# Norm blocks over x held on chip, ACT as the normalising engine, and value rows from f32r parts

**Profile.** The page is one execution under the profiler, slowest core; times in us unless marked ns, Lnnn a source line. Parts: engine busy times, 40 slices in busy tenths (PEclk is TensorE's granted clock), DMA queues, the critical chain, the costliest instruction groups (busy, mean ns, idle before and its releaser), DMA issues. The chain is left out here.

```text
span 1357.7 us, 24722 instructions
## 1 busy us (share of the span) xinstructions
PE 1229.6 (91%) x7334; PEld 721.3 (53%) x7334; DVE 1045.5 (77%) x1366; ACT 762.6 (56%) x1398; POOL 527.3 (39%) x536
## 2 busy tenths in 40 slices
PE   5687489999999999999999999998899999999997
PEld 4564333333333333333333333325698998899887
DVE  6889988888888889888888888803577567557753
ACT  4555307777777878777877787762423223322320
POOL 4232266666676677500000000002534544455353
PEclk9999859999999999999999999967999999999999
DMA  6345741222222222210111011005724433542422
GB/s 188 108 113 203 246 110 52 78 83 67 78 78 74 81 66 75 71 56 24 44 44 55 24 46 42 1 1 176 237 47 115 98 58 106 125 91 56 110 32 32
DMA packets 99475, 115.12 MB, mean 85 GB/s; under 512 B 23505, under 2 KB 71388, under 8 KB 99424
## 3 DMA queue, kind: packets, MB, share of 16 engines
q1 hardware_dynamic: 76336, 92.86, 22.3%
q0 software_dynamic: 23088, 21.66, 8.7%
HBM read 67.00 MB, written 68.44 MB: 100 GB/s over the span
## 5 line engine op out<-in xcount | busy, mean ns | idle before, releaser
L1139 DVE TENSOR_REDUCE mx<-psum 128x1 f32<-128x1024 f32 x512 | 606.4, 1220 | 72.0 <-PE psum L989 70.8
L1119 ACT ACTIVATE pt<-psum 128x512 f32<-128x512 f32 x1024 | 536.0, 602 | 140.8 <-PE psum L976 138.4
L989 PE MATMUL psum<-kst,qst 48*128 48x512 f32 x1024 | 404.3, 476 | 16.0 <-DVE mx L1139 14.3
L976 PE MATMUL psum<-qst,kst 50*128 50x512 f32 x1024 | 387.1, 457 | 33.4 <-ACT pt L1119 18.6
L976 PEld LDWEIGHTS psum<-qst,kst 50*128 50x128 f32 x1024 | 171.0, 188 | 327.9 <-ACT pt L1119 296.4
L947 POOL DMA_INDIRECT slot_rows<-stage,where x256 | 251.2, 981 | 101.5 <-issue 68.9
L1004 PE MATMUL psum<-pt,vgr 128*17 128x512 f32 x2048 | 277.2, 614 | 0.7 <-ACT pt L1119 0.7
L989 PEld LDWEIGHTS psum<-kst,qst 48*128 48x128 f32 x1024 | 170.9, 190 | 49.1 <-DVE mx L1139 36.1
L1321 POOL COPY turn<-heads 128x256 f32 (+1 forms) x32 | 18.2, 579 | 375.3 <-PEq L1402 357.4
L1445 PE MATMUL psum<-w_high,h_high 128*128 128x256 f32 x512 | 145.0, 283 | 0.0
L1445 PE MATMUL psum<-w_high,h_low 128*128 128x256 f32 x512 | 144.2, 282 | 0.0
(11 more groups left out here) (144 smaller groups left out, 1273.9 us busy)
## 6 DMA issues: line engine op xcount, KB each, us to landing
w<-in_W SPq DMA_DIRECT2D x16, 1024.0 KB, 7.4
qst<-q_parts SPq DMA_DIRECT2D x192, 64.0 KB
kst<-k_parts SPq DMA_DIRECT2D x192, 64.0 KB
rows<-slot_rows SPq DMA_DIRECT2D x8, 1060.0 KB, 5.6
q_parts<-parts SPq DMA_DIRECT2D x16, 512.0 KB, 3.0
k_parts<-parts SPq DMA_DIRECT2D x16, 512.0 KB, 2.8
vgr<-values SPq DMA_DIRECT2D x16, 272.0 KB, 2.5
stage<-xrow POOLq DMA_DIRECT2D x32, 132.5 KB, 2.5
```

Of the source, the lines that this page charges most:

```text
L976: pe.matmul(ps[:, TB + BANK[("tile", u * HG + n)], :], kst[rows, par, j % HP, kt // 4, kt % 4 * P:(kt % 4 + 1) * P], qst[rows, par, half, ...
L989: last = pe.matmul(ps[:, SB + 2 * (slot_of(s) % 2) + half, :], qst[rows, par, qt // 4, j % HP, qt % 4 * P:(qt % 4 + 1) * P], kst[rows, par ...
L1119: act.activation(pt[:, u % 2, j, :], ps[:, TB + BANK[("tile", u * HG + n)], :], ACT.Exp, scale=SCALE).then_inc(exp_done, 1)
L1139: dve.tensor_reduce(mx[:, qt // 4, j, qt % 4:qt % 4 + 1], ps[:, SB + 2 * (slot_of(s) % 2):SB + 2 * (slot_of(s) % 2) + 2, :] .rearrange("p ...
```

**Old kernel.**

- time, median of 3 runs: 1351.57 us (1350.98 to 1361.72)
- the profiled execution's own time: 1359.35 us
- its span: 1357.7 us
- PE / DVE / ACT / Pool busy: 91% / 77% / 56% / 39% of the span
- norm blocks and first projections, 0 to 80 us: PE busy 50.7, DVE 59.0, ACT 39.1, Pool 33.4 us

**Reference program.**

```python
x = L0_attn_x                                   # (4, 1024, 256), f32
xn = _layernorm(x, axis=-1)                     # (x - mean) / sqrt(var + 1e-5)
# attention on xn: 16 heads of 16, rotary q and k
q, k, v = split(xn @ Wq + bq), split(xn @ Wk + bk), split(xn @ Wv + bv)
q, k = _rope(q), _rope(k)
weights = softmax(q @ k.T / sqrt(256))
attn = merge(weights @ v) @ Wo + bo
# experts on xn: each of 8 experts takes its 1024 best tokens
scores = softmax(xn @ Wr)                       # (4096, 8)
G, idx = top_k(scores.T, 1024)
h = gelu(xn[idx] @ W1 + b1)
moe = zeros.at[idx].add(G * (h @ W2 + b2))
out = x + attn + moe
```

**Modification.** x_all holds all of x in SBUF, in space on the right side that the stacks of the attention use later, so all loads of x are issued at the start. DVE makes statistics, the reciprocal root and a shift of -mean/std, for groups of one or two blocks; ACT normalises by Identity with scale and bias. PE takes two transposed blocks ahead and multiplies value rows as three f32r products (high x high, high x low, low x high) in place of one f32 product. The softmax of the router is one batch over all tokens, its second half between rotary products on DVE. The fills of kst move between the blocks on Pool, and values has another order in SBUF.

```diff
+        with ExitStack() as rows:
+            x_all = rows.enter_context(nc.sbuf_tensor("x_all", [P, NBLK, BT, D], F32, side="right"))
...
-        self.values = sb("values", [P, GROUPS, QT, HG, DH + 1])
+        self.values = sb("values", [P, B, QT, H, DH + 1])
...
-    def load_values(self, sp, g, par):
-        sp.dma_start(self.vgr[:, par, :, :, :].rearrange("p t h d -> p (t h d)"),
-                     self.values[:, g, :, :, :].rearrange("p o t h d -> p (o t h d)")).then_inc(self.values_in[par], 16)
+    def load_values(self, sp, b, hg, par):
+        sp.dma_start(self.vgr[:, par, :, :, :].rearrange("p t h d -> p t (h d)"),
+                     self.values[:, b, :, hg * HG:(hg + 1) * HG, :].rearrange("p o t h d -> p (o t) (h d)"))\
+            .then_inc(self.values_in[par], 16)
...
-    xin = sb("xin", [P, 2, BT, D])
-    xn = sb("xn", [P, 2, BT, D])
+    XB = 4
+    xn = sb("xn", [P, XB, BT, D])
...
-    wvr = sb("wvr", [P, KC, D + E])
+    wvr = xn[:, XB - 1, :, :].rearrange("p t d -> p (t d)")[:, 0:KC * (D + E)].rearrange("p (k d) -> p k d", k=KC)
+    wvh = sb("wvr_high", [P, KC, D + E], F32R)
+    wvl = sb("wvr_low", [P, KC, D + E], F32R)
...
+    logits = probt.rearrange("p (t e) -> p t e", e=E)
+    x_of = [x_all[:, n, :, :] for n in range(NBLK)]
+    GROUPED = {0: (0, 1), 1: (1, 2), 3: (2, 4), 5: (4, 6), 7: (6, 8)}
+    GROUP_OF = [n for n, (lo, hi) in enumerate(GROUPED.values()) for _ in range(lo, hi)]
+    flat = xn[:, 0, 0, :].rearrange("p (h c e) -> p h c e", h=2, e=E)
...
+            load_x(0)
             sp.dma_start(keep.ident[:, :], a["c_ident"]).then_inc(s_w, 16)
-            load_x(0, 1)
+            load_x(1)
             for kc in range(KC):
                 rows = slice(kc * P, (kc + 1) * P)
                 sp.dma_start(wvr[:, kc, 0:D], a["Wv"][rows, :]).then_inc(s_w, 16)
                 sp.dma_start(wvr[:, kc, D:D + E], a["Wr"][rows, :]).then_inc(s_w, 16)
             sp.dma_start(bv[:, :], a["bv"].partition_broadcast(P)).then_inc(s_w, 16)
+            for n in range(2, NBLK):
+                load_x(n)
             for q, w in enumerate(("Wq", "Wk")):
                 sp.dma_start(wqk[:, q, :, :], a[w].rearrange("(c p) n -> p c n", p=P)).then_inc(s_wqk[q], 16)
+            def store_xn(n):
+                sp.wait_ge(s_xn, n + 1)
+                sp.dma_start(row_blocks[n], xn[:, n % XB, :, :]).then_inc(s_store[n % XB], 16)
+            for n in range(2):
+                store_xn(n)
...
+            def x_low(n):
+                pool.wait_ge(s_xnt, n + 1)
+                pool.tensor_tensor(xntl[:, :, n * BLK:(n + 1) * BLK], xt[:, n % 2, :, :],
+                                   xnth[:, :, n * BLK:(n + 1) * BLK].bitcast(F32), ALU.subtract).then_inc(s_xlow, 1)
+            def w_low(q):
                 pool.wait_ge(s_whigh, q + 1)
                 pool.tensor_tensor(wqkl[:, q, :, :, :], wqk[:, q, :, :].rearrange("p c (h w) -> p c w h", w=2),
                                    wqkh[:, q, :, :, :].bitcast(F32), ALU.subtract).then_inc(s_wlow, 1)
-            for k in range(2):
-                x_low(NBLK - 2 + k, k)
+            pool.wait_ge(s_wvhigh, 1)
+            pool.tensor_tensor(wvl[:, :, :], wvr, wvh[:, :, :].bitcast(F32), ALU.subtract).then_inc(s_wvlow, 1)
+            for n in range(NBLK):
+                x_low(n)
+                if n >= NBLK // 2 and n < NBLK // 2 + HP:
+                    pool.wait_ge(s_xlow, n + 1)
+                    fill(n - NBLK // 2)
+                    pool.wait_ge(s_ones, n - NBLK // 2 + 1)
+                if n >= NBLK - 2:
+                    w_low(n - (NBLK - 2))
...
-            def normalise(i, k, n):
-                dve.wait_ge(s_std, n + 1)
-                dve.reciprocal(rstd[:, k, :], std[:, k, :]).then_inc(s_stat, 1)
-                dve.wait_ge(s_stat, 2 * BT + 1)
-                dve.sem_inc(s_stat, -(2 * BT + 1))
-                dve.wait_ge(s_store[k], i * 16 + 16)
-                for t in range(BT):
-                    last = dve.tensor_scalar(xn[:, k, t, :], xin[:, k, t, :], mean_var[:, k, t, 0:1],
-                                             rstd[:, k, t:t + 1], ALU.subtract, ALU.mult)
-                last.then_inc(s_xn, 1)
-            def values(n, i, k):
-                for t in range(BT):
-                    dve.wait_ge(s_vr, n * BT + (t + 1))
-                    dve.tensor_tensor(stacks.values[:, bass.ds(i * HG, HG), k * BT + t, :, 0:DH],
-                                      ps[:, 4 + t, 0:D].rearrange("p (g h d) -> p g h d", g=HG, d=DH),
-                                      bv[:, :].rearrange("p (g h d) -> p g h d", g=HG, d=DH), ALU.add)
-                dve.tensor_copy(lg[:, k, :, :], ps[:, 4:4 + BT, D:D + E]).then_inc(s_v, 1)
-                dve.wait_ge(s_v, n + 2)
-                dve.tensor_reduce(lmax[:, k, :], lg[:, k, :, :], AX_X, ALU.max).then_inc(s_soft, 1)
+                    dve.bn_aggr(mean_var[:, n, t, :], stats[:, k, t, :]).then_inc(s_stat, 1)
+                if n in GROUPED:
+                    lo, hi = GROUPED[n]
+                    dve.wait_ge(s_stat, (n + 1) * 2 * BT)
+                    dve.tensor_scalar(var_eps[:, lo:hi, :], mean_var[:, lo:hi, :, 1], EPS, None, ALU.add).then_inc(s_var, 1)
+            def scale_and_shift(n):
+                lo, hi = GROUPED[n]
+                turn = GROUP_OF[n]
+                dve.wait_ge(s_std, turn + 1)
+                dve.reciprocal(rstd[:, lo:hi, :], std[:, lo:hi, :]).then_inc(s_rstd, 1)
+                dve.wait_ge(s_rstd, turn + 1)
+                dve.scalar_tensor_tensor(out=shift[:, lo:hi, :], in0=mean_var[:, lo:hi, :, 0], scalar=-1.0,
+                                         in1=rstd[:, lo:hi, :], op0=ALU.mult, op1=ALU.mult).then_inc(s_shift, 1)
+            def values(n):
+                b, at = n // 2, n % 2 * BT
+                for half in range(2):
+                    dve.wait_ge(s_vr, n * 2 + (half + 1))
+                    tiles = slice(at + half * 2, at + half * 2 + 2)
+                    banks = slice(4 + half * 2, 6 + half * 2)
+                    dve.tensor_tensor(stacks.values[:, b, tiles, :, 0:DH],
+                                      ps[:, banks, 0:D].rearrange("p t (h d) -> p t h d", d=DH),
+                                      bv[:, :].rearrange("p (h d) -> p h d", d=DH).unsqueeze(1).to_broadcast([P, 2, H, DH]),
+                                      ALU.add).then_inc(s_val, 1)
+                    dve.tensor_copy(logits[:, n * BT + half * 2:n * BT + half * 2 + 2, :], ps[:, banks, D:D + E]).then_inc(s_v, 1)
+            def soft_shift():
+                dve.wait_ge(s_v, 2 * NBLK)
+                dve.tensor_reduce(lmax[:, :], logits, AX_X, ALU.max).then_inc(s_soft, 1)
                 dve.wait_ge(s_soft, 1)
-                dve.tensor_tensor(lsh[:, k, :, :], lg[:, k, :, :],
-                                  lmax[:, k, :].unsqueeze(2).to_broadcast([P, BT, E]), ALU.subtract).then_inc(s_sh, 1)
-            def probabilities(n, k):
-                dve.wait_ge(s_ex, n + 1)
-                dve.tensor_reduce(lsum[:, k, :], lexp[:, k, :, :], AX_X, ALU.add).then_inc(s_soft, 1)
+                dve.tensor_tensor(logits, logits, lmax[:, :].unsqueeze(2).to_broadcast([P, TILES, E]),
+                                  ALU.subtract).then_inc(s_sh, 1)
+            def probabilities():
+                dve.wait_ge(s_ex, 1)
+                dve.tensor_reduce(lsum[:, :], logits, AX_X, ALU.add).then_inc(s_soft, 1)
                 dve.wait_ge(s_soft, 2)
-                dve.reciprocal(lrec[:, k, :], lsum[:, k, :]).then_inc(s_soft, 1)
+                dve.reciprocal(lrec[:, :], lsum[:, :]).then_inc(s_soft, 1)
                 dve.wait_ge(s_soft, 3)
-                dve.sem_inc(s_soft, -3)
-                dve.tensor_tensor(keep.tail[:, bass.ds(n * BT, BT), 0:E], lexp[:, k, :, :],
-                                  lrec[:, k, :].unsqueeze(2).to_broadcast([P, BT, E]), ALU.mult).then_inc(s_prob, 1)
-            def blocks(i, last):
-                for k in range(2):
-                    n = i * 2 + k
-                    if not (last and k == 1):
-                        normalise(i + k, 1 - k, n + 1)
-                    values(n, i, k)
-                    if not last:
-                        statistics(i + 1, k)
-                    probabilities(n, k)
-            statistics(0, 0)
-            normalise(0, 0, 0)
-            statistics(0, 1)
+                dve.tensor_tensor(keep.tail[:, :, 0:E], logits, lrec[:, :].unsqueeze(2).to_broadcast([P, TILES, E]),
+                                  ALU.mult).then_inc(s_prob, 1)
+                dve.wait_ge(s_prob, 1)
+                dve.wait_ge(s_store[0], NBLK // XB * 16)
+                for half in range(2):
+                    last = dve.tensor_copy(flat[:, half, :, :],
+                                           keep.tail[:, :, 0:E].rearrange("p (c h) e -> p h c e", h=2)[:, half, :, :])
+                last.then_inc(s_flat, 1)
+            statistics(0)
```

(214 more changed lines are left out.)

71 lines of the change are left out of this document (20 added, 51 removed).

**After the run.** Run time went down by 1.0%.

The changed kernel takes 1337.91 us (median of 20 runs, 1333.86 to 1355.15) against 1351.23 us (1346.79 to 1362.36) for the kernel before: 13.3 us less, ratio 0.9895 with a 95% interval of 0.9865 to 0.9926. The ratio leaves out the two slowest runs of the changed kernel, 1354.41 and 1355.15 us.

What follows compares the result with a forecast made beforehand. The norm blocks were taken as a serial stage paced by DVE with round trips to ACT, TensorE setting the new round. Projections 18 us sooner, about 3 given back; 1351.6 less 15.5 made 1336 us, range 1329 to 1345 (8 in 10).

Steps and rivals of the forecast that it cites:

- Round of 5 to 5.5 us instead of 8.7: Norm blocks: TensorE's products and transposition set a round of about 5 us; with stalls 5 to 5.5, against 8.68 before.
- TensorE gains little from the f32r products: Value products in the norm blocks: 24 f32r products cost at most 4.3 us, against 4.6 for eight f32 ones.
- First projection near 59 us: Start of q/k projections: first value product near 17 us, projections near 59 us instead of 76.89, 18 us less.
- 3 us given back between first projection and second rotary tile: Softmax end and flattening behind four rotary products on DVE hold up the second projection, giving back about 3 us.
- All behind it moves along: From DVE's second rotary tile, near 69 instead of 84.04, everything behind moves 15 us earlier, each stage awaiting the one before.
- The way to the slower side: TensorE at half clock through shorter rounds, blocks 8 us or more, short-piece value loads delaying attention's start: then 1356 us.

**Why the prediction was right, and where a step of it was off.**

The main cause: the norm blocks' round fell from 8.7 to 5.2 us, because the change took work off both engines that the round passed through, the normalisation (3.3 us a round) off DVE and the repeated table loads (2.6 us a round) off ACT. The q and k projections started 18.0 us sooner for it, attention 12.7 us, and the kernel took 13.3 us less.

Runs with parts of the change show how the halves depend on each other. With the normalisation alone moved to ACT in the kernel before, the kernel took 1350.1 us, against 1350.7 for the kernel before beside it: nothing gained. With everything of the change kept but the normalisation put back on DVE, it took 1350.4 us: nothing gained either. But when Pool's two fills of kst (3.5 us each, between the blocks in the changed kernel) were also moved behind the blocks, the kernel with the normalisation on DVE had its first projection at 61.50 us and its attention at 160.67, where the kernel before has 76.89 and 169.51, and its ratio to before was 0.9892. So the move is worth 11.8 us at the first projection with the fills between the blocks and 9.9 us without them, and the rest of the change is worth 15.4 us there without the move, once no fill stands in the way. Which part of the rest carries that was not separated: the table loads, the batched softmax, x held on chip, two transposed blocks ahead, or copies of 1024 columns. The f32r products don't.

- **Round of 5 to 5.5 us instead of 8.7.** The size is right, in part by luck: transpositions after the first two stand 5.3, 5.6, 5.4, 3.9 and 6.0 us apart, 5.2 on average. The forecast had TensorE's own work set about 5 us and the stalls add up to 0.5. The round is 3.9 us where nothing stalls, and 3.8 to 3.9 in the last three rounds with the fills moved behind the blocks; the other 1.3 us are stalls, where a shift or a fill is in the way. ACT normalises in 2.08 us, where 1.6 was taken; its copies of 1024 columns cost 1.0 each, where up to 1.18 was taken.
- **TensorE gains little from the f32r products.** Right in the outcome. At 2.4 GHz they start 0.12 us apart, 24 in 2.9 us, well under the bound of 4.3 that was given; the f32 products take 3.8 us a block at that clock, and the 4.6 they were set against is a mean over blocks at both clocks. With the value rows from one f32 product again the first projection came 3.2 us sooner and the time was 1339.6 us, no different: the three products bring nothing here. That they save 0.9 us a block and lose it to the wait for Pool's low part (5.5 us in all) fits this, but is not shown by itself.
- **First projection near 59 us.** Right: 58.84, 18.0 us sooner. The first value product came at 15.8 us, where 17 was taken, and eight blocks took 43.0 us. The two fills of 3.5 us that Pool does between the blocks were only named as a stall; with them moved behind the blocks the projection came 7.2 us sooner, of which about 1 us is the clock of the last block.
- **3 us given back between first projection and second rotary tile.** This term was too small: it measured 5.1 us (18.0 less 12.9). The pieces of the softmax stand where they were expected, and the flat copy ends at 66.3. What was left out is what the wait does to TensorE. After 4.5 us of standing still the second projection begins at 0.50 of the clock, 1.2 GHz (66.5 to 69.3 us), and takes 3.7 us from its first pair of products to its last where the first projection took 2.4. That is 1.3 of the 2.1 us that the term was short; the other 0.8 is the wait itself. With the softmax pieces ahead of the rotary products instead, the wait is gone, the clock is 1.00 there, and the second tile starts 5.7 us sooner.
- **All behind it moves along.** Right: 12.9 us at the second rotary tile, 12.7 at the start of attention, 12.8 late in attention, 13.3 between the medians. The value loads in short pieces now take 3.1 us from issue to landing instead of 2.5, and nothing waits for them. The forecast took 15.5 us off, though its own terms, 18 less 3, give 15; half a microsecond of the 2.2 by which it missed has no term behind it, and the rest is the point above.
- **The way to the slower side.** The half clock came in two short stretches: in the last block (0.50 from 53.4 to 55.8 us) and in the second projection. The last block took 5.4 us from its first value product to the first projection, against 4.3 in an execution of the kernel with the softmax pieces put ahead, where the clock was 1.00. So the two cost about 1.1 and 1.3 us, not the 20 that were named. The other blocks from 20 us on ran at the full clock.

How much of the way to 18 us each part has is not a sum, as they interact. The batched softmax alone wasn't tried; that it is needed beside the move is argued from ACT's filled rounds (7.0 of 7.87 us) in the kernel with the move alone.

**What to carry to other kernels.**

A move from a full engine to its partner pays only if the partner has room in its round: count there what the partner already does, table loads first. Work that is put off to make a loop short needs a place where its engine waits anyway. The end of the softmax, behind the first rotary products, held up TensorE for 4.5 us; ahead of them it cost nothing. And an engine that is idle 61% of the kernel, as Pool here, still sets the pace where a filler stands in front of the piece that another waits for. Before a part is called necessary, take away what collides with it: the normalisation on DVE cost the whole gain only as long as Pool's fills stood beside it.

**What the runs showed of the hardware.**

Two kinds of DVE instructions stretched beside Pool: tensor_scalar from SBUF to SBUF, and one with two operands from SBUF. Four tensor_scalar of 128x256 took 1.38 us with Pool idle, 3.28 us beside one pair of low parts of 512 columns, 5.5 us beside two of 1024 columns, 12.2 us beside two low parts and two fills. The small shift, two operands from SBUF, took 2.1 us beside a low part where it took 0.17 us otherwise, as the timeline of the changed kernel shows for DVE and Pool, and it held ACT's normalisation for 2.4 us:

```profile
16.05 2.37 POOL L410 TENSOR_TENSOR xn_t_low<-xt,xn_t_high 128x1024 fp32r<-128x1024 f32 x1 [4.01 <-ACT xt L661]
...
16.35 2.09 DVE L477 SCALAR_TENSOR_TENSOR shift<-mean_var,rstd 128x8 f32<-128x8 f32 x1
...
18.48 2.08 ACT L651 ACTIVATE xn<-x_all,shift,rstd 128x256 f32<-128x256 f32 x4 [2.39 <-DVE shift L477]
```

Statistics (1.40 us for four) and evictions from PSUM (0.68 us) kept their lengths beside Pool, and so did ACT's normalisation (2.07 to 2.10 us), even beside a fill. The Trainium skill, page "SBUF — State Buffer", section "Who interferes with whom", says that DVE and Pool have one port pair in common, that a DVE tensor_scalar in a two-port mode needs it, that a DVE instruction with two SBUF inputs collides with a Pool instruction that reads SBUF, and that the one that comes second blocks for the whole instruction of the other. The traces here agree: in the group of 12.2 us each of the four tensor_scalar took 2.5 to 3.7 us, alone about 0.35, and Pool's four took 2.3 to 3.5 us each. ACT took 2.1 us for the four whatever Pool did, and so is the better place for a normalisation that runs beside Pool.

A table switch on ACT took 1.3 us and no more in the trace of before: the load starts at 38.77 us, 0.02 us after the copy ahead of it has ended, and the exponential at 40.06. Two of them a round were 2.6 of the 8.7 us.
